# A new static order of steps, half-size context pieces, added bf16 matmuls on constants, and all row norms on VectorE, in a five-attention transformer stack

### Which function is being tuned?

```python
# per core: x (256, 128), ctx (1601, 128), cond (128,), 16 heads of 8
x = L0(x, cond, ctx)   # one-head attention on ctx, router over 3 experts, gate
# L1: self attention, attention on ctx, MLP with gelu; shifts, scales and gates from cond
x = x + gate_a * (attention(modulate(ln(x))) @ W_proj + b_proj)
x = x + attention(ln(x) @ W_qc, ln(ctx) @ W_kvc) @ W_cproj + b_cproj
x = x + gate_m * (gelu(modulate(ln(x)) @ W_mlp1 + b_mlp1) @ W_mlp2 + b_mlp2)
# L2: the same, with a mask over ctx and its own affine norms; ctx taken as it is
# L3: one attention on the rescaled norm of ctx
x = x + attention(ada_ln(x) @ Wq, ada_ln(ctx) @ Wkv) @ Wp + bp
```

### What was edited?

Context projections and transposes are cut into four pieces of up to 512 columns where there were two of up to 1024. The cost table gets other numbers, costs by piece, and the loads of ScalarE's function table; the rules by which extras go into waits change, and dummy steps load the gelu and the exp table ahead of their use. Six norms whose Newton steps ran on GpSimd run on VectorE, and the first guess of the inverse root takes one operation where it took two. The self attention's key stack is made in two steps of four pairs; its rows of ones come from a fourth, one-row product on TensorE in place of ScalarE's bias. Where the scheduler foresees that TensorE is idle for over 0.34 us before a step that writes PSUM, it issues matmuls of 512 bf16 columns on constants into the bank that the step is about to overwrite, one for each 0.24 us of the wait, which is capped at 3 us.

```diff
@@ -47,7 +47,8 @@
 TURN = 1024
-TURNS_OF_CTX = -(-CT * 128 // TURN)
+CTXW = 512
+TURNS_OF_CTX = -(-CT * 128 // CTXW)
 MXW = 401
...
@@ -87,7 +88,7 @@
 
-ON_POOL = ((3, 0), (4, 0), (6, 0), (6, 1), (7, 0), (7, 1))
+ON_POOL = ()
 PROTO_TURNS = -(-CT * T // TURN)
...
@@ -95,20 +96,24 @@
 
-NORM_ON_DVE, NORM_ON_POOL = (("DVE", 3.3),), (("DVE", 1.5), ("POOL", 2.9))
+NORM_ON_DVE, NORM_ON_POOL = (("DVE", 3.1),), (("DVE", 1.5), ("POOL", 2.9))
 COST = {
-    "turn": (0.2, ("ACT", 0.47)), "query": (0.25, ("ACT", 0.7), ("DVE", 0.85)), "self_keys": (0.25, ("ACT", 0.7), ("DVE", 0.85)),
-    "self_values": (0.25, ("ACT", 0.3)), "self_stack": (1.5, ("ACT", 1.4)), "stack": (0.75, ("ACT", 0.6)),
-    "max": (0.13, ("DVE", 0.52)), "self_max": (0.16, ("DVE", 0.66)), "negated": (None, ("DVE", 0.62)),
-    "neg": (0.07, ("ACT", 1.2)), "scores": (0.36, ("ACT", 1.03)), "values": (0.57,), "take": (None, ("ACT", 0.4)),
-    "spread": (0.6, ("DVE", 0.6)), "o_turn": (0.2, ("ACT", 0.3)), "project": (0.25,), "mlp_out": (1.0,),
-    "hidden": (1.0, ("ACT", 1.17)), "ctx_values": (1.6, ("ACT", 0.85)), "ctx_turn": (0.6, ("ACT", 1.1)),
-    "ctx_keys": (1.75, ("ACT", 2.15)), "ctx_split": (None, ("POOL", 3.0)), "ctx_ratio": (None, ("POOL", 11.0)),
-    "gates": (0.5, ("DVE", 1.0)), "biases": (1.0, ("DVE", 0.9)), "add_bias": (None, ("POOL", 5.0)),
+    "turn": (0.3, ("ACT", 0.46)), "query": (0.3, ("ACT", 0.73), ("DVE", 0.9)), "self_keys": (0.3, ("ACT", 0.73), ("DVE", 0.9)),
+    "self_values": (0.3, ("ACT", 0.45)), "self_stack": (1.1, ("ACT", 0.65)), "stack": (0.87, ("ACT", 0.65)),
+    "max": (0.15, ("DVE", 0.51)), "self_max": (0.21, ("DVE", 0.66)), "negated": (None, ("DVE", 0.66)),
+    "neg": (0.1, ("ACT", 1.2)), "scores": (0.36, ("ACT", 1.03)), "values": (0.57,), "take": (None, ("ACT", 0.4)),
+    "spread": (1.0, ("DVE", 0.58)), "o_turn": (0.2, ("ACT", 0.3)), "project": (0.25,), "mlp_out": (1.1,),
+    "hidden": (1.0, ("ACT", 1.5)), "ctx_split": (None, ("POOL", 3.0)), "ctx_ratio": (None, ("POOL", 8.0)),
+    "gates": (0.5, ("DVE", 1.0)), "biases": (1.0, ("DVE", 0.9)), "add_bias": (None, ("POOL", 5.0)), "gelu_set": (None, ("ACT", 1.28)), "exp_set": (None, ("ACT", 1.28)),
 }
-DRAIN, HOP, LOAD = 0.2, 0.06, 17.0
+COST_OF_PART = {"ctx_values": 3 * ((1.03, ("ACT", 0.6)),) + ((0.3, ("ACT", 0.27)),),
+                "ctx_turn": 3 * ((0.56, ("ACT", 0.6)),) + ((0.15, ("ACT", 0.27)),),
+                "ctx_keys": 3 * ((0.87, ("ACT", 1.2)),) + ((0.15, ("ACT", 0.5)),)}
+DRAIN, HOP, LOAD = 0.12, 0.06, 17.0
+TABLE = 1.28
 AT_ONCE = 0.08
-NEEDED_AHEAD = 2
+NEEDED_AHEAD = 4
+GAP_OVER, ACT_OVER = 0.0, 0.5
 
...
@@ -189,11 +195,11 @@
         if name == "self_stack":
-            return [("self_keys", *step[1:])]
+            return [("self_keys", *step[1:3])]
         if name == "stack":
             return [("query", u, step[2])]
         if name in ("max", "self_max"):
-            keys_ = ([("self_stack", u, h) for h in range(HALVES)] if u in SELF_UNITS else [("k_loaded", u)])
+            keys_ = ([("self_stack", u, h, step[3] * BP // GP) for h in range(HALVES)] if u in SELF_UNITS else [("k_loaded", u)])
             return keys_ + [("stack", u, step[2], step[3] * BP // GP)]
...
@@ -242,7 +251,7 @@
         assert at is not None, step
-        cost, *after = COST[step[0]]
+        cost, *after = cost_of(step)
         if norm_of(step):
...
@@ -250,9 +259,19 @@
         else:
+            idle = at - busy["PE"]
+            if bank_of(step) and ("self_values", 0, 0) in end and idle > 0.34:
+
+                WARM[step] = int((min(idle, 3.0) - 0.1) / 0.24)
             busy["PE"] = at + cost
             at += cost + DRAIN
+        wanted = {"scores": "exp", "hidden": "gelu"}.get(step[0])
+        if step[0] in ("gelu_set", "exp_set"):
+            table[0] = step[0][:-4]
         for k, (engine, took) in enumerate(after):
+            if engine == "ACT" and wanted and wanted != table[0]:
+                table[0] = wanted
+                took += TABLE
             if step[0] == "scores" and k == 0 and len(scored) >= 2:
...
@@ -262,6 +281,9 @@
             taken.append(step)
+        if step == ("hidden", 0, HALVES - 1):
+            add(step)
+            return emit(("exp_set",))
         if norm_of(step):
...
@@ -271,7 +293,7 @@
         if u in SELF_UNITS:
-            return at + [("self_keys", u, s), ("query", u, s), ("self_values", u, s), ("self_stack", u, s),
+            return at + [("self_keys", u, s), ("query", u, s), ("self_values", u, s), ("self_stack", u, s, 0), ("self_stack", u, s, 1),
                          ("stack", u, s, 0), ("stack", u, s, 1)]
...
@@ -298,24 +320,24 @@
     extras = [(("ctx_values", 1, c), ("add_bias",), (1, 0, 0)) for c in range(TURNS_OF_CTX)]
-    extras += [(("ctx_ratio",), ("take", 1, 0, 0), (1, 0, 8))]
-    extras += [(("ctx_keys", 3, c), ("take", 1, 0, 0), (1, 0, 12 + 5 * c)) for c in range(TURNS_OF_CTX)]
-    extras += [(("ctx_split", 3, c), None, (1, 0, 18)) for c in range(CHUNKS)]
+    extras += [(("ctx_keys", 3, c), None, (1, 0, 8 + 4 * c)) for c in range(TURNS_OF_CTX)]
+    extras += [(("ctx_split", 3, c), None, (1, 0, 20)) for c in range(CHUNKS)]
+    extras += [(("ctx_ratio",), ("take", 1, 0, 0), (1, 0, 20))]
     extras += [(("ctx_values", 3, c), ("take", 1, *last), (3, 0, 0)) for c in range(TURNS_OF_CTX)]
-    extras += [(("ctx_turn", "L3", c), None, (3, 0, 5 + 5 * c)) for c in range(TURNS_OF_CTX)]
-    extras += [(("ctx_keys", 4, c), ("take", 2, *last), (3, 0, 15 + 5 * c)) for c in range(TURNS_OF_CTX)]
+    extras += [(("ctx_turn", "L3", c), None, (3, 0, 4 + c)) for c in range(TURNS_OF_CTX)]
+    extras += [(("ctx_keys", 4, c), None, (3, 0, 8 + 4 * c)) for c in range(TURNS_OF_CTX)]
     extras += [(("ctx_split", 4, c), None, (3, 0, 21)) for c in range(CHUNKS)]
-    extras += [(("ctx_values", 4, c), ("take", 2, *last), (3, 1, 10 + 5 * c)) for c in range(TURNS_OF_CTX)]
-
-    def extra(until=None, gap=None):
+    extras += [(("ctx_values", 4, c), ("take", 2, *last), (3, 1, 10 + 3 * c)) for c in range(TURNS_OF_CTX)]
+
+    def extra(until=None, gap=None, act_free=None):
 
         while extras:
             step, after, due = extras[0]
             if after is not None and after not in end:
                 return False
-            cost = COST[step[0]][0]
+            cost, act = cost_of(step)[0], cost_of(step)[1][1]
             if until is not None and due <= until or cost is None or gap is not None and start_of(step) is not None and (
-                    start_of(step) - busy["PE"] + cost <= gap):
+                    start_of(step) - busy["PE"] + cost <= gap and busy["ACT"] + act <= act_free):
                 emit(extras.pop(0)[0])
...
@@ -362,7 +384,10 @@
             first = min(found, key=lambda k: (k[1], k[0]))
-            if extra(gap=first[1] - busy["PE"] + 0.3):
+            gap, act_free = first[1] - busy["PE"] + GAP_OVER, first[1] + cost_of(first[2])[0] + DRAIN + ACT_OVER
+            if first[2][0] in ("max", "self_max"):
+                gap, act_free = max(gap, busy["DVE"] - busy["PE"] - 0.2), act_free + 3.0
+            if extra(gap=gap, act_free=act_free):
                 continue
...
@@ -391,6 +416,8 @@
                     emit(("take", u, s, b))
+            if (u, s, n) == (1, HALVES - 1, TURNS[u] - 1):
+                emit(("gelu_set",))
             if n == TURNS[u] - 1:
...
@@ -917,26 +947,23 @@
                 buf, of = free_turn(step), {"L1": ctx_norm, "L3": ctx_rows}[which]
-                for t in range(8 * c, min(8 * c + 8, CT)):
+                for t in range(4 * c, min(4 * c + 4, CT)):
                     r = rows_in(t)
-                    at = (t - 8 * c) * 128
+                    at = (t - 4 * c) * 128
                     ins = pe.transpose(buf[:, at:at + r], of[0:r, t, :], ident[0:r, 0:r])
                 ins.then_inc(st_full, 1)
 
             def project_ctx(step, c, weight, src):
 
                 buf = free_turn(step)
-                end = min((c + 1) * TURN, NC)
-                for a in range(c * TURN, end, 512):
-                    b = min(a + 512, end)
-                    ins = pe.matmul(buf[:, a - c * TURN:b - c * TURN], weight, src[:, a:b], start=True, stop=True)
-                ins.then_inc(st_full, 1)
+                a, b = c * CTXW, min((c + 1) * CTXW, NC)
+                pe.matmul(buf[:, 0:b - a], weight, src[:, a:b], start=True, stop=True).then_inc(st_full, 1)
 
             def project_ctx_rows(step, c, weight, src):
 
                 buf = free_turn(step)
-                for t in range(8 * c, min(8 * c + 8, CT)):
-                    r, at = rows_in(t), (t - 8 * c) * D
+                for t in range(4 * c, min(4 * c + 4, CT)):
+                    r, at = rows_in(t), (t - 4 * c) * D
                     ins = pe.matmul(buf[0:r, at:at + D], src[:, 128 * t:128 * t + r], weight, start=True, stop=True,
...
@@ -1161,15 +1188,17 @@
                 for n, pair in enumerate(pairs):
-                    ins = accumulate(buf[:, n * QH:(n + 1) * QH],
```

(73 more changed lines are left out.)

### What did one profiled run look like?

The page is one execution under the profiler, slowest core; times in us unless marked ns, Lnnn a source line. Parts: engine busy times, 40 slices in busy tenths (PEclk is TensorE's granted clock), DMA queues, the critical chain, the costliest instruction groups (busy, mean ns, idle before and its releaser), DMA issues.

```text
span 513.9 us, 13672 instructions; the slowest of 8 cores (507.4 to 513.9 us)
## 1 busy us (share of the span) xinstructions
PE 424.0 (83%) x5522; PEld 264.7 (51%) x5522; DVE 306.3 (60%) x802; ACT 289.1 (56%) x406; POOL 91.2 (18%) x135
## 2 busy tenths in 40 slices
PE   1779959687899889877657789998897989889986
PEld 1468746366145446555643542544564646546643
DVE  2571366625979586620248479867853694679910
ACT  2311345564048676876536621767676737758785
POOL 2920524870000072200000000003422002200000
PEclk9988779578659897989767955989997986979989
DMA  7983000466000056400000000002470000000000
GB/s 216 309 272 87 0 1 2 96 158 197 0 1 3 1 134 167 153 3 1 1 0 2 2 1 0 3 3 66 129 254 5 4 1 1 3 1 3 8 3 8
DMA packets 9152, 29.56 MB, mean 58 GB/s; under 512 B 1010, under 2 KB 2035, under 8 KB 8580
## 3 DMA queue, kind: packets, MB, share of 16 engines
q1 hardware_dynamic: 9092, 28.69, 19.6%
HBM read 21.12 MB, written 9.20 MB: 59 GB/s over the span
## 4 chain that ended last, share of the span: by engine, by line
PE 59%; DVE 17%; ACT 15%; issue 7%; DMA 1%; SPq 1%; ACTq 0%
PE banks L1229 16%; DVE chunk_max L1679 10%; PE banks L1181 9%; PE st L1208 8%; ACT probs L1449 6%; PE st L905 4%; PE st L940 3%; ACT q_stack L1442 2%; PE banks L1241 2%; PE st L932 2%; PE st L1063 2%; PE banks L1047 1%; PE banks L1144 1%; PE banks L905 1%; DMA columns<-in_columns 1%
## 5 line engine op out<-in xcount | busy, mean ns | idle before, releaser
L1679 DVE TENSOR_REDUCE chunk_max<-banks 128x1 f32<-128x401 f32 (+1 forms) x384 | 195.3, 566 | 53.3 <-PE banks L1181 50.3
L1449 ACT ACTIVATE probs<-st 128x1024 f32<-128x1024 f32 x172 | 172.7, 1023 | 48.3 <-PE st L1208 45.3
L1229 PE MATMUL banks<-probs,v_ones 128*16 128x128 f32 (+1 forms) x2752 | 119.0, 296 | 11.8 <-ACT probs L1449 10.1
L1181 PE MATMUL banks<-k_stack,q_stack 64*128 64x401 bf16 (+1 forms) x384 | 116.5, 379 | 14.1 <-DVE chunk_max L1679 9.0
L1229 PEld LDWEIGHTS banks<-probs,v_ones 128*16 128x16 f32 (+1 forms) x2752 | 63.9, 101 | 45.2 <-ACT probs L1449 26.6
L1208 PE MATMUL st<-q_stack,k_stack 64*128 64x128 bf16 (+1 forms) x1248 | 72.8, 232 | 4.7 <-ACT q_stack L1442 3.0
L1181 PEld LDWEIGHTS banks<-k_stack,q_stack 64*128 64x128 bf16 x384 | 30.7, 97 | 74.6 <-issue 71.4
L1208 PEld LDWEIGHTS st<-q_stack,k_stack 64*128 64x128 bf16 (+1 forms) x1248 | 49.9, 101 | 23.6 <-issue 15.7
L869 POOL TENSOR_TENSOR kf<-kf,k_parts 128x401 f32<-128x401 f32 (+1 forms) x12 | 11.4, 948 | 210.0 <-ACT k_parts L1301 210.0
L1442 ACT ACTIVATE q_stack<-banks 8x512 bf16<-8x512 bf16 x40 | 23.6, 589 | 44.0 <-PE banks L1197 43.4
L1712 DVE RECIPROCAL den_inv<-banks 128x16 f32<-128x16 f32 x10 | 2.6, 257 | 47.9 <-PE banks L1241 47.9
(11 more groups left out here) (211 smaller groups left out, 461.4 us busy)
## 6 DMA issues: line engine op xcount, KB each, us to landing
k_stack<-stack_image SPq DMA_DIRECT2D x6, 1601.0 KB, 11.6
stack_image<-k_parts SPq DMA_DIRECT2D x18, 400.2 KB, 5.8
main_weights<-in_weights_main SPq DMA_DIRECT2D x1, 2304.0 KB, 23.2
stack_image<-in_fixed_rows SPq DMA_DIRECT2D x8, 200.1 KB
const_bits<-in_const_bits SPq DMA_DIRECT2D x1, 1568.0 KB, 27.2
k_stack<-in_weights_proto SPq DMA_DIRECT2D x1, 1408.0 KB, 11.9
k_stack<-in_weights_sequence SPq DMA_DIRECT2D x1, 1284.5 KB, 16.0
ctx_rows<-in_ctx_rows SPq DMA_DIRECT2D x1, 832.0 KB, 8.3
```

Of the source, the lines that this page charges most:

```text
L1181: pe.matmul(free_bank(step)[:, 0:n], q_stack[head, pair, half(s)], stack(u)[head, pair, c * MXW:c * MXW + n], start=True, stop=True).then_ ...
L1229: ins = pe.matmul(ob[32 * k:32 * k + VW, (at % 2) * T + par * QH:(at % 2) * T + (par + 1) * QH], vx[VALUES_OF[u]][0:r, t, head, :], probs[ ...
L1449: act.activation(p, buf, ACT.Exp, scale=SCALE8).then_inc(st_read, 1)
L1679: dve.tensor_reduce(chunk_max[:, i, par, c:c + 1], buf[:, 0:min(MXW, NC - c * MXW)], AX.X, ALU.max).then_inc(ring_read["dve"], 1)
```

### How fast was the old version?

| | |
|---|---|
| time, median of 3 | 517.0 us (513.01 to 517.08) |
| the profiled execution, its own time | 515.73 us |
| its span on the slowest core | 513.9 us (cores from 507.4) |
| mean granted TensorE clock, by core | 0.837 to 0.851 of full |
| TensorE matmuls busy | 424.0 us, 83% of the span |
| VectorE busy | 306.3 us, 60% |
| ScalarE busy | 289.1 us, 56% |
| GpSimd busy | 91.2 us, 18% |
| share of the chain that ended last | TensorE 59%, VectorE 17%, ScalarE 15%, issue 7% |

### Did it help?

The edit saved 3.6% of the run time.

The kernel after takes 499.71 us (median of 4 runs, 495.21 to 503.7), the kernel before 517.04 us in the same comparison. The ratio is 0.964, with a 95% interval of 0.959 to 0.968: it is faster by 3.6%.

A forecast was written before the change was run, and what follows sets the result against it. TensorE was taken as busiest over the span, with VectorE setting the pace in the maxima's stretches. Clock 6, tables 3, norms 3 and pieces with order 4 sum to 16 us, so 517 goes to 501 us, range 488 to 513.

The forecast's parts named there:

- 6 us of clock: Waits between the units: constant matmuls give back a quarter to a third of the low clock's cost, about 6 us net.
- 3 us of tables: Between first MLP product and gelu: two or three function table loads of 1.28 us leave the path, 3 us.
- 3 us of norms: Six norms shortened, 2.6 us on GpSimd to about 1.6 us on VectorE, half of that on the path: 3 us.
- 4 us of pieces and order: Waits across the kernel: smaller pieces and the new order fill a few with context work, 4 us.
- 40 us of TensorE's chain: Windows at 240 us and like it, outside VectorE's own stretches: some 40 us estimated at about two thirds of the clock.
- the clock buys nothing where VectorE sets the end: Stretches of the maxima: a higher clock gains nothing there, because VectorE sets the end.
- the road to 522 us: Twelve constant matmuls at 0.43 us overrun a 3 us wait by 2 us, in some ten places; slower over 1%: 0.08.
- sum of 2.6 us: Norms on GpSimd: three Newton rounds and the scaling, 3 x (0.34 + about 0.26) + 0.80 = 2.6 us.
- half of that is on the path: Six norms moved to VectorE: half of their shortening was taken to lie on the path, 3 us.

### Why the prediction of 501 us was right in its time and off in its terms

**Main cause.** Units 0 to 4 are the five attentions behind the first block. The kernel became faster by 3.6% (499.7 us, a ratio of 0.964 to the kernel before) mainly because its static list of steps has a better order. With the constant matmuls taken away the new kernel still took 499.21 us (ratio 0.970), and with the six norms also back on GpSimd, and planned there, 502.08 us (again 0.970). The kernel before with nothing but new numbers in its cost table, and so the same 13672 instructions in another order, took 502.57 us (ratio 0.974). That list does more of the last attention's chunk maxima before unit 3 ends (39 where it was 30): from the end of unit 3 to the end of unit 4's first half it took 46.9 us where it was 57.7 us, with VectorE busy for 35.9 us where it was 42.7 us. TensorE is the busiest engine; without constant matmuls the new order leaves it waiting 496.3 - 422.4 = 73.9 us where it was 89.9 us, at nearly the same busy time. That is 16.0 us of the 17.6 us between those two spans. The granted clock rose along with it, from 0.84 to 0.88; a rise to 0.96 in the old order brought only 0.4%, so by that measure the clock is a small part of it.

**Total.** The prediction was 501 us from 6 us of clock, 3 us of tables, 3 us of norms and 4 us of pieces and order. The time is 499.7 us, but the first three terms were too large, together by some 6 to 9 us, and the last was too small by about 12 us. That they nearly cancelled is luck.

**The clock, 6 us.** The direction was right, the size twice too large: the constant matmuls are worth 0.6% in the new kernel (0.970 to 0.964, with intervals that overlap and medians that are equal) and 0.4% in the old (512.77 us, 0.993 to 0.998), so 2 to 3 us or less. The mean clock rose from 0.84 to 0.96 all the same. The prediction took 40 us of TensorE's chain, outside VectorE's stretches, to run at two thirds of the clock, and a quarter to a third of what that costs to come back. Its sum is loose: a third of 40 us is 13 us, and a quarter to a third of that is 3 to 4 us, near what was measured, and not 6. So the stretch and the mechanism were right, and the size of what comes back failed. Unit 2 is such a stretch of the chain, and there it holds: 50.3 us at a clock of 0.76 became 46.5 us at 1.00 in the old order, and 49.3 us became 44.0 us in the new (2.7 and 3.3 us by means over all cores). That the clock buys nothing where VectorE sets the end holds too: in unit 3 the clock rose from 0.88 to 0.99 and the time stayed (118.6 and 119.1 us), with VectorE busy for 101 and 103 us of it. Leaving out the 71 constant matmuls ahead of maxima cost nothing (496.0 us, ratio 0.963). The clock fell while VectorE set the pace: in the kernel before, the stretch from 130 to 140 us had a clock of 0.63 and TensorE busy 9.08 of 10 us by the records, with VectorE busy throughout. The Trainium skill, "TensorE: Matmul & The Clock Gate", Part 1, says that the throttled state is the default and that activity releases it; the trace agrees, in that filling the waits of the old kernel took its clock from 0.84 to 0.96. The Trainium skill, "TensorE: Matmul & The Clock Gate", Part 2, has bf16 matmuls of 512 columns at about 216 ns from start to start at the full clock. The trace agrees: five of them in a row after unit 1 took 1.24 us and one alone 0.38 us, which leaves 0.86 us for four starts, 0.215 us each.

**Overrun of constant matmuls, the road to 522 us.** The prediction feared twelve of them at the lower clock in some ten waits. That did not come. The waits that the scheduler foresees are mostly short: 84 of the 105 filled ones get a single matmul, and the largest number is six. At the full clock five of them took 1.24 us, where 0.24 us each was planned.

**Function tables, 3 us.** The term counts two or three loads of ScalarE's function table at their full 1.28 us as off the path, and is too large. The load ahead of one of the four gelus is gone from the path: that gelu starts 0.04 us after its product ends (250.25 and 250.29 us), where it was 0.83 us before (252.59 and 253.42 us), as the load ran partly beside the product. Of the 8 loads after 90 us, six still stand ahead of a gelu or an exponential, and two were moved into the dummy steps. The other one moved had stood ahead of the first exponential of unit 2, which started 0.55 us after its product ended (274.39 and 274.94 us). So the two can have brought about 1.3 us by these places, and no more than 2.6 us (2 x 1.28). Their effect was not isolated by a run. The load's 1.28 us agrees with the Trainium skill, "ScalarE: Activation LUTs", "What ACT_TABLE_LOAD costs".

**Norms, 3 us.** The prediction has six norms shortened by 1.0 us each on VectorE, half of it on the path. The length was too small: a norm took 4.60 us on GpSimd and 3.01 us on VectorE, from the sum to its end. Its sum of 2.6 us for the Newton rounds and the scaling on GpSimd leaves out the time between instructions; they took 3.2 us (362.00 to 365.22 us). The value was too large: moved alone in the old kernel, with the scheduler told, the six norms made it slower by 0.9% (520.73 us), and in the new kernel no gain was measured (0.970 on either engine, each within about 0.5%). They add work to VectorE, busy 314.6 against 306.3 us in the old kernel. The step that failed is "half of that is on the path": a list planned with the longer norms lost nothing by them. Put back on GpSimd in a list planned for VectorE they cost 13 us, which shows what an unforeseen 1.6 us is worth in a static list, and not what a norm is worth.

**Pieces and order, 4 us.** The mechanism, waits filled by smaller pieces and a new order, was named and mis-sized: the new kernel without constant matmuls and with the norms on GpSimd was faster by 3.0%, some 16 us, with the table steps and the key stack in two steps in it. Undone one at a time, with the norms on VectorE, planning maxima two turns of scores ahead in place of four cost about 0.6%, and pieces of 1024 columns cost 2.5%. These do not add up to parts of a sum, as each changes the whole list: the old kernel with the large pieces reached 0.974 by its costs alone.

**What stays open.** Which of the cost numbers matter, and how far the better order comes from their being truer, and how far from a favourable draw. Not all are nearer the traces: the second MLP product went from 1.0 to 1.1 us and takes 1.16 us, but the gelu went from 1.17 to 1.5 us and takes 1.14 us. The key stack in two steps, the table steps and the rules for the context work were not taken out alone. The lists planned anew gave ratios from 0.970 to 1.009, and one with a better motive (shorter norms) went the wrong way.

### What carries over to other kernels?

When a static list fixes the order of all engines, try other numbers in the scheduler's cost table before buying faster steps: here they alone brought 2.6%. Let the scheduler see every change: 1.6 us more on six steps that it did not foresee cost 13 us. Judge each single change with the list planned anew, and expect the order alone to move the time by a per cent or more: shorter norms came out 0.9% slower. In this kernel a low granted clock was worth mending only in a stretch where the chain through TensorE set the end, and the 75 constant matmuls outside the maxima gave the same time as all 146 (ratios 0.963 and 0.964).

### What did the runs show of the hardware?

Three things were not expected. The granted clock and the time hardly go together in this kernel: a clock of 0.96 with 512.8 us (old order with constant matmuls), 0.88 with 499.2 us (new order without), 0.92 with 496.0 us (new order with 75 of them). Records that call TensorE busy for 9.08 of 10 us stood beside a clock of 0.63, so a high busy share by the records does not show that the clock is kept. And moving one norm from GpSimd to VectorE shortened its scaling of 128x128 f32 from 0.80 to about 0.35 us and the whole norm from 4.60 to 3.01 us; the Trainium skill, "GPSIMD Engine Reference", "Key points", puts VectorE at about twice the speed in elementwise work. The scaling, at 2.3 times, agrees roughly; the whole norm, the first part of which runs on VectorE in both kernels, is 1.5 times as fast.
